# How many groups ahead of their use the row gathers of a four-layer graph network may run

**Profile.** How to read it: one execution, slowest core, us unless ns; L and a number is a source line. 1 busy time by engine, 2 the same in 40 slices (tenths; PEclk the granted TensorE clock), 3 DMA queues, 4 the chain that set the end, 5 groups by cost and what they waited for, 6 DMA issues and landing times. The chain is left out here.

```text
span 5749.5 us, 103554 instructions
## 1 busy us (share of the span) xinstructions
PE 3469.0 (60%) x22175; PEld 2915.5 (51%) x22176; DVE 3394.4 (59%) x10007; ACT 1242.4 (22%) x2263; POOL 3729.2 (65%) x3308
## 2 busy tenths in 40 slices
PE   4555656325444444444443366666664699999987
PEld 4555555325333444434443355555554577777775
DVE  5444544688633333433332767777777777777666
ACT  1111111148522222222221301111111322222211
POOL 4777777300078888888887077777772477777760
PEclk7777777655555555555555756766666899999998
DMA  4333333118765555555655344444443366666651
GB/s 130 105 104 106 105 104 105 34 49 217 209 101 86 88 88 87 87 86 87 88 87 68 133 130 129 129 129 128 128 128 116 105 178 180 179 181 180 178 156 61
DMA packets 580576, 685.75 MB, mean 119 GB/s; under 512 B 93054, under 2 KB 423322, under 8 KB 580348
## 3 DMA queue, kind: packets, MB, share of 16 engines
q0 software_dynamic: 228544, 338.51, 28.4%
q1 hardware_dynamic: 351932, 346.29, 21.7%
HBM read 592.74 MB, written 91.71 MB: 119 GB/s over the span
## 5 line engine op out<-in xcount | busy, mean ns | idle before, releaser
L1114 POOL DMA_INDIRECT acc<-R,a_idx x832 | 1309.1, 1573 | 270.2 <-issue 198.9
L1378 POOL DMA_INDIRECT X<-table_ps,r_idx x832 | 812.4, 976 | 409.6 <-issue 224.9
L1189 POOL DMA_INDIRECT R<-table_kv,h_idx x832 | 808.9, 972 | 405.7 <-issue 253.1
L611 POOL DMA_INDIRECT R<-table,c_idx x784 | 745.1, 950 | 263.6 <-issue 211.2
L1056 PE MATMUL psum<-R,a_oht 128*128 x2496 | 353.2, 284 | 835.1 <-DVE a_oht L1022 835.1
L1056 PEld LDWEIGHTS psum<-R,a_oht 128*128 128x128 bf16 x2496 | 259.3, 104 | 948.8 <-issue 892.7
L1216 PE MATMUL psum<-R,h_oh 128*128 128x137 f32 x1664 | 376.0, 392 | 379.9 <-DVE R L1296 375.4
L642 PE MATMUL psum<-R,c_oh 128*128 x1664 | 334.5, 364 | 412.5 <-ACT R L652 286.7
L1395 PE MATMUL psum<-w_L_gnn_re_w,r_ea 128*128 128x256 f32 x1664 | 506.7, 386 | 78.6 <-DVE r_oht L1439 77.2
L1216 PEld LDWEIGHTS psum<-R,h_oh 128*128 128x128 f32 x1664 | 318.0, 274 | 423.5 <-DVE R L1296 413.0
L1039 DVE TENSOR_TENSOR a_idx<-a_away,a_col 128x4 int32<-128x4 f32 x208 | 34.1, 164 | 843.6 <-POOLq L1113 843.5
(11 more groups left out here) (280 smaller groups left out, 6602.0 us busy)
## 6 DMA issues: line engine op xcount, KB each, us to landing
R<-src_rows SPq DMA_DIRECT2D x208, 256.0 KB
r_ea<-in_ea_t SPq DMA_DIRECT2D x832, 64.0 KB
R<-in_ea_t SPq DMA_DIRECT2D x196, 256.0 KB
R<-rel_rows SPq DMA_DIRECT2D x104, 256.0 KB
R<-lo_rows SPq DMA_DIRECT2D x104, 256.0 KB
a_rel<-rel_rows SPq DMA_DIRECT2D x208, 128.0 KB
h_rel<-rel_rows SPq DMA_DIRECT2D x208, 128.0 KB
r_rel<-rel_rows SPq DMA_DIRECT2D x208, 128.0 KB, 3.5
```

The lines of the kernel that those rows point to most:

```text
L611: g.indirect_dma_start(out=rows[:, u, :], out_offset=None, in_=table, in_offset=bass.IndirectOffsetOnAxis(ap=idx[:, j // GROUPS % 2, u:u + ...
L1114: g.indirect_dma_start(out=accs[u % ACCS], out_offset=bass.IndirectOffsetOnAxis(ap=idx[:, u:u + 1], axis=0), in_=out_rows[:, u, :], in_off ...
L1189: g.indirect_dma_start(out=rows[:, u, :], out_offset=None, in_=table, in_offset=bass.IndirectOffsetOnAxis(ap=idx[:, u:u + 1], axis=0)).the ...
L1378: g.indirect_dma_start(out=rows[:, u, :], out_offset=None, in_=table, in_offset=bass.IndirectOffsetOnAxis(ap=idx[:, u:u + 1], axis=0)).the ...
```

**Old kernel.**

| what | value |
|---|---|
| profiled execution, its own time | 5751.28 us |
| its span | 5749.5 us |
| GpSimd (POOL) busy | 3729.2 us, 65% |
| VectorE (DVE) busy | 3394.4 us, 59% |
| TensorE (PE) busy | 3469.0 us, 60% |
| convolution gathers, first and last start | 76.8 to 1059.6 us |
| heads gathers, first and last start | 3304.4 to 4365.3 us |
| relation gathers, first and last start | 4522.9 to 5587.2 us |
| convolution gather, issue to landing, min/median/max | 2.4/2.5/3.7 us |
| heads gather, issue to landing | 2.7/2.8/3.2 us |
| relation gather, issue to landing | 2.7/4.1/5.1 us |

**Task.**

```python
# layer 0, convolution
h = node_h @ w1.T + b1
msg = silu(h[src] + (edge_attr @ we.T + be))
agg = segment_sum(msg, dst, N)
...
# layer 2, attention heads (8 heads of 16)
score = clip(einsum('ehd,ehd->eh', K[src], Q[dst]) / sqrt(D), -5, 5)
m = V[src] * softmax_over_dst(score)[:, :, None]
...
# layer 3, relation
rel_inputs = concatenate([objects[src], objects[dst], edge_attr], axis=-1)
rel_effects = relu(rel_inputs @ w1 + b1) @ w2 + b2
agg_effects = segment_sum(rel_effects, dst, N)
```

**Patch.** Each of the three waits asks for a later count (or, in the convolution, starts from a smaller preset). A convolution or relation gather group n then starts only when group n - 2 has been used, a heads group when the messages of n - 3 are made. The number of buffers stays 16, and no instruction is added or taken away.

```diff
+AHEAD = 2
+HEADS_AHEAD = 3
...
-                v.sem_inc(row_free, GROUPS)
+                v.sem_inc(row_free, AHEAD)
...
-                            g.wait_ge(msg_ready, GROUPS * i + u // G + 1)
+                            g.wait_ge(msg_ready, GROUPS * i + u // G + 1 + GROUPS - HEADS_AHEAD)
...
-                            g.wait_ge(summed, 2 * (GROUPS * i + u // G) + 2)
+                            g.wait_ge(summed, 2 * (GROUPS * i + u // G) + 2 + 2 * (GROUPS - AHEAD))
```

**After the run.** Slower: a run takes 1.0% more time than it did.

The changed kernel takes 5813.27 us (median of 9 runs, 5787.72 to 5834.83) against 5751.60 us (10 runs, 5746.92 to 5767.15): ratio of the means 1.0101, 95% interval 1.0082 to 1.0121. It is 1% slower, and its times spread over 47 us where those of before spread over 20. The profiled execution took 5802.19 us, its span is 5800.4 us.

A forecast was written before the change was run, and what follows sets the result against it. The prediction took GpSimd's indirect DMA gathers to set the pace in three loops, with VectorE using each group as it lands. 0 us removed and perhaps 0 to 3 us added gave 5756 us, range 5747 to 5768.

The forecast's parts named there:

- GpSimd never gets four groups ahead: Gather loops: GpSimd is never stopped by its permission to run four groups ahead, as VectorE eats each group on landing.
- the sum for convolution and relation: Convolution and relation gathers: 3 us and 1.3 us spare under the shorter lead, so 0 us removed there.
- the spare time in heads: Heads loop: releasing messages end at 3803.51, the gather they will gate begins at 3804.64, 1.1 us spare.
- the 0 to 3 us that the sum allowed for disturbed groups: Whole kernel: perhaps 0 to 3 us added where a landing up to 5.1 us or a phase's first turn uses the spare.
- The rival named: Heads and relation: VectorE register loads push release past spare, 104 turns at 0.25 us, about 26 us, 5782 us; slower chance 0.07.

**Why the prediction was wrong.**

The forecast was no change, 5756 us with a range of 5747 to 5768. Measured: 5813.27 us, ratio 1.0101 (1.0082 to 1.0121), slower.

**Main cause.** The gate of the heads loop went from the messages of four groups back to those of three groups back, and that event ends only 0.3 us before it would hold the gather up. Once GpSimd and VectorE fall out of their usual step, GpSimd is stopped every second group, and the period of those groups is 5.6 instead of 5.1 us. 108 of 205 groups ran so in the profiled execution: 108 x 0.50 = 54 us, and the heads gathers took 1115.4 instead of 1060.9 us. With the heads gate put back to four groups, and everything else of the change kept, the kernel took 5756.94 us (ratio 1.0001). With the heads gate alone it took 5809.92 us. With the heads gate on an earlier event, the key product of two groups back, it took 5758.71 us (ratio 1.0003). VectorE makes that key product just before the messages of three groups back, so this gate only opens 1.7 us earlier, and under either gate at most two groups are gathered ahead of their key product: it is the time of the release that costs. What first puts the two engines out of step is in most cases a pause of GpSimd whose cause stays open (point 3).

**What held.** "GpSimd never gets four groups ahead" is right, and so is the sum for convolution and relation: 982.5 and 1063.3 us from first to last gather after, 982.8 and 1064.3 before. In 122 of relation's 206 groups less than 2 us lay between the releasing add and the gather, in six of them 0.81 to 0.84 us, and three groups had pauses of up to 1.5 us inside, yet relation lost nothing. Why it falls back into step and heads does not stays open.

**The step that failed** is the spare time in heads: "1.1 us spare", read as the distance from the end of the messages (3803.51 us) to the start of the gather (3804.64 us), and with it the 0 to 3 us that the sum allowed for disturbed groups. The runs showed 0.3 us spare, and 54 us.

1. The distance isn't the margin. From the end of the releasing instruction to the start of a gather that has waited for it 0.81 us pass, as every stopped gather of the changed kernel shows (messages end at 3703.01, gather starts at 3703.82). So 0.3 us was spare. A gather that goes straight through shows the distance and hides the latency.
2. The 1.12 us was taken for slack between two engines that run free. It was 1.12 or 1.13 us in 203 of 205 groups of the kernel before, while the period went from 5.02 to 5.24 us. Such a constant is a sign of a coupling. Here the last gather of a group starts at 3803.25, inside the message multiply (3802.83 to 3803.51), takes 1.08 us instead of 0.95, and ends at 3804.33, that is 0.82 us after the multiply; the next gather follows 0.30 us later. 0.82 + 0.30 = 1.12. It is so in 204 of the 208 last gathers.

```profile
3803.25 1.08 POOL L1189 DMA_INDIRECT R<-table_kv,h_idx  x1 [0.30 <-issue]
```

   The messages set the time of the gather that they would later gate. In this step a gate at 0.81 us is met in every group, which is why a page of the steady state shows no cost.
3. The step can be lost. In group 3 of the kernel before (counted from 0), the first gather starts 0.18 us before the end of the messages that the new gate asks for. With a lead of four nothing held it, and the group after the next was in step again. With the heads gate alone changed, that group was stopped, and the loop stayed out of step up to group 50. In the profiled execution of the whole change the step was lost three times, each time right behind a pause of 1.6 us between the first two gathers of a group. A stopped group's last gather lasts up to 1.50 us, its rows are used 4.1 us after the start of that gather (the median), VectorE's key product waits for them, the messages that come next in VectorE's order are late by it, and the group behind the next is stopped again: this keeps itself up, for 49 groups at the longest. In the four kernels with this gate and VectorE's old order the step was lost 14 times, 12 of them right behind such a pause. What the pause is stays open, and so does whether a lead of four would have absorbed it, since there no heads gather pauses.

I had asked of the trace only whether one typical turn leaves room. The question that decides was what happens after a disturbance, and it needs the whole distribution and the loop around it: late landing, late key product, late messages, late gather.

**The rival named** (register loads on VectorE push the release past the spare, 26 us over 104 turns) had the right kind of end, a release past the spare, but the wrong place and size: it spread the cost over heads and relation, and relation paid nothing. No run took the register loads out, so what part they have, if any, isn't shown.

**A smaller error.** The change was said to add or take away no instruction; it adds one. In heads the two waits of GpSimd had shared one register value, and the change gives them two, which is one register instruction more per turn of four groups. It costs nothing: a kernel with that same GpSimd loop and a lead of four took 5756.94 us, and one with the loop of before and a lead of three took 5804.30 us.

The Trainium skill, page "SBUF — State Buffer", section "SBUF: two separate sides", says that VectorE and GpSimd share a port pair under an exclusive lock, that an operation of VectorE with two inputs in SBUF takes it against a GpSimd operation that reads SBUF, and that the other one waits until it ends. The trace agrees: the message multiply and the one-hot compare both have two SBUF inputs, and a gather that starts inside one and takes longer than usual ends about 0.82 us behind it, after up to 1.50 us, while 78 gathers of the changed kernel that start inside the product from PSUM (L1264) keep their 0.95 us. In the same section the Trainium skill has whichever starts first keep the ports for its whole instruction, and there the trace differs: in the kernel before, 206 multiplies start while a gather runs, and they take 0.68 to 0.69 us all the same.

**What to carry to other kernels.**

Measure the margin of a gate as the distance from the releasing instruction's end to the gated start, less the latency that only a gather that has really waited shows; here 1.12 - 0.81 us. A margin that is met in every steady group can still be too small, since a deeper lead lets a disturbed group go by unstopped, as with group 3 of the kernel before; look at the few groups that differ and ask what each would have met. When you do shorten a lead, gate on an event that ends well before the gather, and keep the wait that frees the buffer: the key product of two groups back cost nothing where the messages of three groups back cost 1%.

**What the runs showed of the hardware.**

- Stopped by a semaphore of VectorE, GpSimd's indirect DMA starts 0.81 us after the end of the VectorE instruction (all 52 stopped groups of the changed kernel, within 0.01 us).
- An indirect DMA that begins during a VectorE operation with two SBUF inputs is held by it: in the kernel before 205 gathers do so and take longer than usual, up to 1.34 us, and each ends 0.81 to 0.83 us after that operation. One that begins in the operation's last 0.08 us keeps its usual time, as the 52 released gathers of the changed kernel do beside the one-hot compare. In the kernel before, this is 22 us of the heads loop (808.9 us busy, against 832 gathers of 0.946 us); with the message multiply moved ahead it is 54 us. The place of one VectorE instruction was worth 32 us of the heads loop.
- With heads gathers gated by the messages of three groups back, GpSimd idles 0.36 to 1.9 us, instead of 0.30, after the first gather of groups 28, 77, 126 and 175, 49 groups apart, in all five profiled executions (in four of them also once or twice halfway between, 0.35 to 0.38 us). With the lead of four, and with the gate on the key product, heads has no pause at all. In relation such pauses stand at groups 28, 126 and 175 of the changed kernel, and none at a lead of four. Each of the 12 pauses of 1.6 us in a heads loop that was in step put it out of step; two others, of 0.7 and 1.9 us, fell into a loop out of step and the next groups were in step again. What the pause is wasn't settled.
- The first gather of a heads group, whose rows travel beside the 128 KB transfer, lands 3.73 us after the start of its instruction (median in the kernel before), the three others 2.73 to 2.92 us; with the transfer cut to 16 KB in as many packets, the first still takes 3.45 us.
